# A shared expert moved into the router's stage, and the weighing of six expert rows split between TensorE and VectorE

## Chip, cores and metric

One NeuronCore of a Trainium2 chip runs the whole program: four layers on 2048 tokens of width 256, in one launch. The metric is the device time of an execution in microseconds. Engines are named as in the profile: PE is TensorE, DVE VectorE, ACT ScalarE, POOL GpSimd, SP SyncE; PEld is TensorE's loading of weights.

## What is computed

The last layer, the one that the change touches, is a mixture of 64 experts with a shared expert beside them. Cut to what matters:

```
router_logits = x @ gate_w.T
topk_w, topk_idx = jax.lax.top_k(softmax(router_logits), 6)
topk_w = topk_w / jnp.sum(topk_w, axis=-1, keepdims=True)
combine = jnp.sum(one_hot(topk_idx, 64) * topk_w[..., None], axis=1)
h = silu(jnp.einsum('th,eih->tei', x, experts_w1))        # 64 experts, 256 -> 176
y = jnp.einsum('tei,ehi->teh', h, experts_w2)             # 176 -> 256
routed_out = jnp.einsum('teh,te->th', y, combine)
g, u = jnp.split(x @ shared_gate_up.T, 2, axis=-1)        # shared expert, 256 -> 352
shared_out = silu(g) * u @ shared_down.T
x = layernorm(x + routed_out + shared_out)
```

All of it is float32. Two layers of attention, retention and feed-forward run ahead of it (0 to 808 us) and are not changed.

## The kernel before

The tokens lie in SBUF as 16 tiles of 128 tokens: `x` with tokens on the partitions, `x_t` turned. `moe` calls three stages one after the other, each a block of its own in which every engine runs a list of instructions written out by hand, with waits on semaphores between them. A block ends when every engine has drained; a barrier and the clearing of the semaphores follow.

**`route`** (the router's stage). TensorE makes the logits (L1555). VectorE takes the six best per token, the softmax (with ScalarE's Exp, L1593), and marks the chosen experts in bf16 (L1624 to L1631, two SBUF tiles each). TensorE ranks the tokens within each expert (L1565 to L1570), VectorE works out the place of every choice (L1663 to L1673, products and reductions in turn), and 96 pairs of one-hot tiles follow, one for each token tile and choice: VectorE writes the high part and every second low part, GpSimd the other low parts (L1547), into rings of 16, and TensorE multiplies them (L1582). From the sums VectorE makes the lists of tokens and destinations. `x` is copied to HBM as `x_rows` (L1502).

**`experts`.** 159 steps over padded tiles of 128 tokens that share an expert. GpSimd gathers the rows with indirect DMAs (L1745); TensorE turns them, multiplies by the expert's up and down weights (L1786, L1795); ScalarE copies and applies Silu; VectorE masks and adds into `sums` (L1861), a ring of 70 tiles; GpSimd scatters the results to `y_rows` in HBM (L1750), ordered by choice and token. At the end GpSimd waits for all scatters.

**`combine`** (the last stage). SyncE loads the shared weights, then for each token tile the six expert rows of its tokens (L1897, 768 KB), into a ring of eight buffers. TensorE makes the shared expert's gate and up products (L1920) for a chunk of four tiles in three units, ScalarE applies Silu (L1948), VectorE multiplies the two (L1959, `fuse_shared`), TensorE makes the down product per tile (L1930). VectorE adds six weighed rows per tile (L1969, `gather`, six dependent multiply-adds), then the down product (L612, `close`), takes the statistics (L620, L623), and scales (L640) after GpSimd's power (L632). VectorE's order is written by hand:

```
fuse_shared(0)
gather(0)
for c in range(NCH):
    if c + 1 < NCH: fuse_shared(c + 1)
    close(c)
    if c + 1 < NCH: gather(c + 1)
    if c >= 1: norm_scale(dve, norm, c - 1)
norm_scale(dve, norm, NCH - 1)
```

The functions that the change touches, with the line numbers of the profile:

## Time and profile before

| | us |
|---|---|
| median of three timed runs (lowest, highest) | 1390.11 (1385.1, 1393.1) |
| the profiled execution | 1385.97 |
| its span in the trace | 1384.3 |
| PE busy | 1118.1 (81% of the span) |
| DVE busy | 860.3 (62%) |
| ACT busy | 592.3 (43%) |
| POOL busy | 571.1 (41%) |

By stage, in the trace's time: the layers ahead to 808, the router's stage to 908, the experts to 1247, the last stage to the end. A row of a group or of the timeline names the line, the engine, the operation, the tile written and the tiles read, and how many; "busy" sums durations, so pipelined instructions can sum to more than the time that they took from first to last. What stands behind an arrow released the instruction from its wait. The granted clock is a share of 2.4 GHz. An f32 product counts as two records on PE.

### The profile page before, as it was taken

The numbers are of one execution on the slowest core, as the hardware profiler recorded it, in microseconds if no ns is written. First come the engines' busy times: TensorE is split into PE (matmuls) and PEld (weight loads), VectorE is DVE, ScalarE is ACT, GpSimd is POOL, SyncE is SP. The second block draws the span as 40 slices with busy tenths as digits, with TensorE's granted clock in tenths as the row PEclk, the third lists the DMA queues.
The fourth block names the chain that finished last, engine by engine and source line by source line (L and its number), as shares of the span: only waits on it lengthen the run. The fifth ranks groups of instructions, "written<-read, shape, count | busy, mean of one in ns | idle before, by whom it ended". The sixth has DMA issues, their size and how long they took to land. (4 is left out here: it accounts for less than half of the span.)

```text
span 1384.3 us, 20820 instructions
## 1 busy us (share of the span) xinstructions
PE 1118.1 (81%) x6214; PEld 644.7 (47%) x6214; DVE 860.3 (62%) x1630; ACT 592.3 (43%) x1210; POOL 571.1 (41%) x569
## 2 busy tenths in 40 slices
PE   5499999999999958898989651669999899985573
PEld 2252222222222234556546440258988788872342
DVE  6399999999999556644645638943333322221756
ACT  1127777777777815551235210035555444430000
POOL 6000546756445636773220010854445765550000
PEclk9789999999999979999999865569999999997876
DMA  4980413432400040000000010058898888876511
GB/s 131 188 170 9 91 22 46 60 38 30 57 9 14 10 160 1 1 1 0 1 1 1 0 63 0 1 161 241 248 244 242 252 257 256 266 229 218 159 38 45
DMA packets 128365, 137.17 MB, mean 99 GB/s; under 512 B 47414, under 2 KB 99350, under 8 KB 128191
## 3 DMA queue, kind: packets, MB, share of 16 engines
q1 hardware_dynamic: 118767, 110.42, 32.2%
q0 software_dynamic: 9216, 25.18, 5.7%
q8 instruction: 51, 0.84, 0.3%
q14 instruction: 59, 0.48, 0.1%
q10 hardware_dynamic: 272, 0.26, 0.1%
HBM read 109.06 MB, written 24.12 MB: 96 GB/s over the span
## 5 line engine op out<-in xcount | busy, mean ns | idle before, releaser
L495 ACT ACTIVATE l_ret_store<-attn_st 128x512 f32<-128x512 f32 x512 | 280.1, 598 | 103.2 <-PE attn_st L406 93.3
L519 DVE TENSOR_REDUCE attn_neg<-attn_mx 128x8 f32<-128x1024 f32 x256 | 299.6, 1204 | 12.9 <-PE attn_mx L386 11.7
L1861 DVE SCALAR_TENSOR_TENSOR exp_sums<-exp_y_ps,moe_mask,exp_sums 128x256 f32 x159 | 77.0, 484 | 203.7 <-PE exp_y_ps L1795 100.4
L406 PE MATMUL attn_st<-attn_q_st,attn_k_st 128*128 128x512 bf16 x512 | 174.1, 384 | 2.9 <-ACT l_ret_store L495 2.1
L1786 PE MATMUL exp_h_ps<-exp_xt,exp_w 128*88 128x128 f32 x1272 | 170.1, 277 | 7.2 <-DMA exp_w<-in_w 6.5
L386 PE MATMUL attn_mx<-attn_k_st,attn_q_st 96*128 96x512 bf16 x512 | 156.3, 387 | 14.5 <-DVE attn_neg L519 14.2
L1795 PE MATMUL exp_y_ps<-exp_w,exp_ht 96*128 96x256 f32 x636 | 164.4, 381 | 0.0
L1786 PEld LDWEIGHTS exp_h_ps<-exp_xt,exp_w 128*88 128x88 f32 x1272 | 148.6, 159 | 22.3 <-DMA exp_w<-in_w 18.8
L418 PE MATMUL attn_o<-l_ret_store,l_ret_tab 128*32 128x512 f32 x1024 | 136.4, 605 | 0.8 <-ACT l_ret_store L495 0.8
L1750 POOL DMA_INDIRECT y_rows<-exp_sums,moe_dst_i x96 | 93.4, 973 | 78.3 <-DVE exp_sums L1861 70.7
L1745 POOL DMA_INDIRECT exp_rows<-x_rows,moe_tok_i x96 | 91.6, 955 | 79.4 <-PE exp_xt_ps L1775 63.7
L406 PEld LDWEIGHTS attn_st<-attn_q_st,attn_k_st 128*128 128x128 bf16 x512 | 48.3, 97 | 155.9 <-ACT l_ret_store L495 114.6
L1795 PEld LDWEIGHTS exp_y_ps<-exp_w,exp_ht 96*128 96x128 f32 x636 | 108.7, 191 | 8.8
L1828 ACT ACTIVATE exp_ht<-exp_h_ps 88x256 f32<-88x256 f32 x159 | 60.4, 380 | 95.6 <-PE exp_h_ps L1786 95.5
L278 POOL CAST attn_neg_parts<-attn_neg 128x128 bf16<-128x128 f32 x16 | 4.6, 289 | 210.4 <-DVE attn_neg L519 210.4
L1822 ACT ACTIVATE exp_xt<-exp_tiles 128x256 f32 x159 | 66.2, 417 | 58.4 <-issue 57.7
L386 PEld LDWEIGHTS attn_mx<-attn_k_st,attn_q_st 96*128 96x128 bf16 x512 | 48.8, 99 | 67.5 <-DVE attn_neg L519 28.6
L1814 ACT ACTIVATE exp_tiles<-exp_xt_ps 128x256 f32<-128x256 f32 x96 | 36.7, 382 | 96.6 <-PE exp_xt_ps L1775 96.6
L354 PE MATMUL attn_st<-keep_x_t,l0b_front 128*128 128x512 f32 x64 | 35.4, 713 | 33.9 <-DVE l0b_front L505 26.7
L632 POOL TENSOR_TENSOR comb_ln_rstd<-comb_ln_var,keep_neg_half 128x4 f32<-128x4 f32 x4 | 4.8, 1197 | 128.4 <-DVE comb_ln_var L625 73.1
L1775 PE MATMUL exp_xt_ps<-keep_ident,exp_rows 128*128 128x128 f32 x192 | 39.0, 285 | 20.7 <-DMA exp_rows<-x_rows,moe_tok_i 20.4
L1547 POOL TENSOR_SCALAR route_hot_low<-route_iota,route_low 128x128 f16<-128x128 bf16 x48 | 31.1, 665 | 59.7 <-DVE route_high L1673 59.7
(275 smaller groups left out, 1795.4 us busy)
## 6 DMA issues: line engine op xcount, KB each, us to landing
exp_w<-in_w SPq DMA_DIRECT2D x318, 176.0 KB
comb_got<-y_rows SPq DMA_DIRECT2D x16, 768.0 KB, 6.7
parts<-l0b_front SPq DMA_DIRECT2D x32, 192.0 KB, 9.8
attn_k_st<-parts SPq DMA_DIRECT2D x48, 128.0 KB, 7.2
attn_q_st<-parts SPq DMA_DIRECT2D x48, 128.0 KB, 7.8
l_ret_tab<-in_tables SPq DMA_DIRECT2D x4, 1024.0 KB, 11.3
keep_x_t<-in_x_t SPq DMA_DIRECT2D x4, 512.0 KB
keep_x<-in_x SPq DMA_DIRECT2D x1, 2048.0 KB, 14.9
```

The costliest lines, as they stand in the source:

```text
L386: mm = pe.matmul(bank[:, half * CH:(half + 1) * CH], q, k_st[g % BUFS][0:STACK, h, half * CH:(half + 1) * CH], start=True, stop=True)
L406: pe.matmul(st_ps[n % BANKS][:], k_st[g % BUFS][:, h, kt * P:(kt + 1) * P], q_st[g % BUFS][:, h, c * CH:(c + 1) * CH], start=True, stop=Tr ...
L418: mm = pe.matmul(o_ps[32 * h:32 * h + 32, :], v_st[:, b, kt, head + h], probs[s % 2][:, h], start=True, stop=True)
L495: act.activation(probs[s % 2][:, h], st_ps[n % BANKS][:], ACT.Exp, scale=SCALE0).then_inc(exp_done, 1)
L519: dve.tensor_reduce(neg[m % 2][:, i], mx_ps[slot["score", n] % 2][:].rearrange("p (j k) -> p j k", k=P), AX.X, ALU.max, negate=True).then_ ...
L1745: pool.indirect_dma_start(rows[t % RB][:], None, a["x_rows"], bass.IndirectOffsetOnAxis(ap=tok_i[:, t:t + 1], axis=0)).then_inc(rows_in[t ...
L1750: pool.indirect_dma_start(a["y_rows"], bass.IndirectOffsetOnAxis(ap=dst_i[:, t:t + 1], axis=0), sums[:, t % RING], None).then_inc(y_out[t ...
L1786: mm = pe.matmul(h_ps[b % 2][0:HALF, j * P:(j + 1) * P], w1[n][:, k, j], xt[b % XB][:, 0, k], start=(k == 0), stop=(k == KT - 1))
L1795: mm = pe.matmul(y_ps[b % 2][:, 0:E], ht[b % 2][:, j], w2[b % B][:, j], start=(j == 0), stop=(j == 1))
L1822: act.activation(xt[b % XB][:], tiles[:, bass.ds(at, 1)], ACT.Copy).then_inc(xt_in, 1)
L1828: act.activation(ht[b % 2][0:HALF], h_ps[b % 2][0:HALF, 0:2 * P].rearrange("p (j t) -> p j t", j=2), ACT.Silu).then_inc(h_in, 1)
L1861: dve.scalar_tensor_tensor(out=sums[:, bass.ds(at, 1)], in0=y_ps[b % 2][:, 0:E].unsqueeze(1), scalar=mask[:, b:b + 1], in1=sums[:, bass.ds ...
```

## The change

The shared expert goes into `route`, the rest of `combine` to the end of the block of `experts`, and `combine` is deleted.

- In `route` SyncE loads the shared weights between `w_r` and the copy of `x`. TensorE makes 12 units of gate and up products (`shared_up`), five after the logits, two after the ranking, five ahead of the one-hot products; and 16 down tiles (`shared_down`), three ahead of the one-hot products, one before every eighth of them from the 16th on, three behind. A down tile also takes in `x` through the identity, so that ScalarE's copy of it replaces `x`. ScalarE applies Silu and copies the up product to SBUF; GpSimd multiplies the two.
- In `experts` SyncE, after the last weights, waits for the scatters and loads all 16 tiles of expert rows into the memory of `tiles` and `sums`, with no ring. ScalarE makes 64 diagonal matrices from the identity and the weights (four choices of each tile). TensorE sums four of six choices per tile with these (`s_ps`, four banks); VectorE adds the other two, then TensorE's sum, takes the statistics tile by tile and scales chunk by chunk, the last chunks of three tiles and one. The ring of gathered rows grows from 8 to 9.

The diff, with the deleted `combine` and unchanged patterns left out:

```diff
+TAKEN = range(TOP - 4, TOP)
+NORM = ((0, 4), (4, 8), (8, 12), (12, 15), (15, 16))
...
 def route(nc, a, keep):
...
         def _(sp):
             sp.dma_start(w_r[:], a["w_router"].rearrange("(k p) n -> p k n", p=P)).then_inc(w_r_in, 16)
+            sp.dma_start(w_up[:], a["w_sh_up"].rearrange("(k p) n -> p k n", p=P)).then_inc(sh_in, 16)
+            for m, width in enumerate(SH_TILES):
+                sp.dma_start(w_down[0:width, m], a["w_sh_down"][m * P:m * P + width]).then_inc(sh_in, 16)
             sp.dma_start(a["x_rows"].rearrange("(t p) n -> p t n", p=P), x[:]).then_inc(x_out, 16)
...
         def _(pool):
+            for n in range(UNITS):
+                width = SH_TILES[n % ST]
+                pool.wait_ge(silu, n + 1)
+                pool.wait_ge(u_in, n + 1)
+                pool.tensor_tensor(sh_h[n // ST][0:width, n % ST], sh_gate[n % 2][0:width], sh_up[n % 2][0:width],
+                                   ALU.mult).then_inc(fuse, 1)
             pool.wait_ge(split, 1)
...
         def _(pe):
+            def shared_up(n):
+                width, at = SH_TILES[n % ST], slice(n // ST * CH, (n // ST + 1) * CH)
+                for j, (bank, free, done) in enumerate(((g_ps, silu, gated), (u_ps, u_in, upped))):
+                    if n:
+                        pe.wait_ge(free, n)
+                    for k in range(KT):
+                        col = j * SHARED + n % ST * P
+                        mm = pe.matmul(bank[0:width, :], w_up[:, k, col:col + width], x_t[:, k, at],
+                                       start=(k == 0), stop=(k == KT - 1))
+                    mm.then_inc(done, 1)
+
+            def shared_down(t):
+                if t >= 3:
+                    pe.wait_ge(sh_kept, t - 2)
+                pe.wait_ge(u_in, UNITS)
+                pe.wait_ge(fuse, (t // TC + 1) * ST)
+                out = s_ps[t % 3][:, 0:E]
+                pe.matmul(out, ident[:], x[:, t], start=True, stop=False)
+                for m, width in enumerate(SH_TILES):
+                    mm = pe.matmul(out, sh_h[t // TC][0:width, m, t % TC * P:(t % TC + 1) * P], w_down[0:width, m],
+                                   start=False, stop=(m == ST - 1))
+                mm.then_inc(sh_made, 1)
...
+            for n in range(5):
+                shared_up(n)
             pe.wait_ge(consts, 14)
             pe.wait_ge(vc, A_VC)
...
+            shared_up(5)
+            shared_up(6)
             pe.matmul(m_ps[:, 0:(TOP - 1) * FULL], zeros[:, 0:P], zeros[:], start=True, stop=False)
...
+            for n in range(7, UNITS):
+                shared_up(n)
+            for n in range(3):
+                shared_down(n)
             for n, (t, k) in enumerate(pairs):
+                if n >= HOTS and n % 8 == 0:
+                    shared_down(n // 8 + 1)
                 pe.wait_ge(hot_in, n + 1)
...
+            for t in range(len(pairs) // 8 + 1, NT):
+                shared_down(t)
...
         def _(act):
+            for n in range(UNITS):
+                width = SH_TILES[n % ST]
+                act.wait_ge(gated, n + 1)
+                if n >= 2:
+                    act.wait_ge(fuse, n - 1)
+                act.activation(sh_gate[n % 2][0:width], g_ps[0:width, :], ACT.Silu).then_inc(silu, 1)
+                act.wait_ge(upped, n + 1)
+                act.activation(sh_up[n % 2][0:width], u_ps[0:width, :], ACT.Copy).then_inc(u_in, 1)
+            act.wait_ge(x_out, 16)
+            for t in range(NT):
+                act.wait_ge(sh_made, t + 1)
+                act.activation(x[:, t], s_ps[t % 3][:, 0:E], ACT.Copy).then_inc(sh_kept, 1)
...
 def experts(nc, a, keep):
-        B, RB, YB, XB, LEAD = 5, 8, 8, 2, 6
+        B, RB, YB, XB, LEAD = 5, 9, 8, 2, 6
...
         def _(sp):
...
+            sp.wait_ge(xt_in, STEPS)
+            for n in range(YB):
+                sp.wait_ge(y_out[n], 16 * len(range(n, FULL, YB)))
+            for t in range(NT):
+                sp.dma_start(got[t], a["y_rows"].rearrange("(k t p) n -> t p k n", k=TOP, p=P)[t]).then_inc(got_in[t], 16)
+            for a0, a1 in NORM:
+                sp.wait_ge(norm["normed"], a1)
+                sp.dma_start(a["out"].rearrange("(t p) n -> p t n", p=P)[:, a0:a1], x[:, a0:a1]).then_inc(stored, 16)
+            sp.wait_ge(stored, 16 * len(NORM))
...
         def _(pe):
...
+            for t in range(NT):
+                if t >= 4:
+                    pe.wait_ge(norm["summed"], t - 3)
+                pe.wait_ge(got_in[t], 16)
+                for i, k in enumerate(TAKEN):
+                    pe.wait_ge(diag_in, t * len(TAKEN) + i + 1)
+                    mm = pe.matmul(s_ps[t % 4][:, 0:E], diag[t * len(TAKEN) + i], got[t][:, k],
+                                   start=(i == 0), stop=(k == TOP - 1))
+                mm.then_inc(weighed, 1)
...
         def _(act):
...
+            act.wait_ge(turned, FULL)
+            for n in range(len(TAKEN) * NT):
+                if n == EARLY:
+                    for m in range(YB):
+                        act.wait_ge(y_out[m], 16 * len(range(m, FULL, YB)))
+                t, k = n // len(TAKEN), TAKEN[n % len(TAKEN)]
+                act.activation(diag[n], ident[:], ACT.Copy, scale=weight[:, t, k:k + 1]).then_inc(diag_in, 1)
...
         def _(dve):
...
+            def total(t):
+                dve.wait_ge(got_in[t], 16)
+                for k in range(TOP - 4):
+                    if k:
+                        dve.wait_ge(added, t * 2 + k)
+                    op = dve.scalar_tensor_tensor(x[:, t], got[t][:, k], weight[:, t, k:k + 1], x[:, t], ALU.mult, ALU.add)
+                    op.then_inc(added, 1)
+                dve.wait_ge(added, (t + 1) * (TOP - 4))
+                dve.wait_ge(weighed, t + 1)
+                norm_add(dve, norm, t, s_ps[t % 4][:, 0:E])
...
+            for n, (a0, a1) in enumerate(NORM):
+                for t in range(a0, a1):
+                    total(t)
+                    measure(t)
+                dve.wait_ge(norm["aggr"], a1)
+                dve.tensor_scalar(norm["var"][:, a0:a1], norm["mv"][:, a0:a1, 1], EPS, None,
+                                  ALU.add).then_inc(norm["var_in"], 1)
+                if n:
+                    scale(n - 1)
+            scale(len(NORM) - 1)
```

How the change stands in the engines' lists, at two places. The first is TensorE in the router's stage, where the one-hot products (into `route_m` and `route_t`) begin. Before, behind the ranking:

```order
L1568 MATMUL route_m<-route_ones,route_sums 64x1
L1570 MATMUL route_t<-route_below,route_count 128x128
L1572 MATMUL route_m<-route_zeros 128x480
L1574 MATMUL route_b<-route_spread,route_ones_f 128x320
L1582 MATMUL route_m<-route_hot_high,route_hot_low 128x96 x5
L1582 MATMUL route_t<-route_hot_high,route_hot_low 128x96
```

Of the change, from its last up unit (`route_g`, `route_u`) on; `sh_h` is the fused tile, and banks `s`, `g`, `u` take the down tiles in turn:

```order
L1581 MATMUL route_g<-keep_x_t,route_w_up 96x512 x2
L1581 MATMUL route_u<-keep_x_t,route_w_up 96x512 x2
L1591 MATMUL route_s<-keep_x,keep_ident 128x256
L1593 MATMUL route_s<-route_w_down,route_sh_h 128x256 x3
L1591 MATMUL route_g<-keep_x,keep_ident 128x256
L1593 MATMUL route_g<-route_w_down,route_sh_h 128x256 x3
L1591 MATMUL route_u<-keep_x,keep_ident 128x256
L1593 MATMUL route_u<-route_w_down,route_sh_h 128x256 x3
L1637 MATMUL route_m<-route_hot_high,route_hot_low 128x96 x5
L1637 MATMUL route_t<-route_hot_high,route_hot_low 128x96
```

Five up units and three down tiles now stand between the product into `route_b` and the first one-hot product.

The second place is VectorE in the last stage. Before, one chunk's fuses and multiply-adds, then the next chunk's fuses and the first chunk's closing:

```order
L1959 TENSOR_TENSOR comb_sh_h<-comb_u,comb_sh_gate 96x512
L1969 SCALAR_TENSOR_TENSOR keep_x<-comb_got,moe_weight,keep_x 128x256 x24
L1959 TENSOR_TENSOR comb_sh_h<-comb_u,comb_sh_gate 128x512 x2
L1959 TENSOR_TENSOR comb_sh_h<-comb_u,comb_sh_gate 96x512
L612 TENSOR_TENSOR keep_x<-comb_y,keep_x 128x256 x4
L620 BN_STATS comb_ln_stats<-keep_x 128x6 x4
L623 BN_AGGR comb_ln_mv<-comb_ln_stats 128x2 x4
L625 TENSOR_SCALAR comb_ln_var<-comb_ln_mv 128x4
```

Of the change, the last tile of the second chunk and the start of the third (`exp_tiles` is the memory that holds the loaded rows, `exp_h_ps` one of the four banks of weighed sums):

```order
L1988 SCALAR_TENSOR_TENSOR keep_x<-exp_tiles,moe_weight,keep_x 128x256 x2
L612 TENSOR_TENSOR keep_x<-exp_h_ps,keep_x 128x256
L1996 BN_STATS exp_ln_stats<-keep_x 128x6
L1998 BN_AGGR exp_ln_mv<-exp_ln_stats 128x2
L2011 TENSOR_SCALAR exp_ln_var<-exp_ln_mv 128x4
L2003 TENSOR_SCALAR keep_x<-keep_x,exp_ln_mv,exp_ln_rstd 128x256 x4
L1988 SCALAR_TENSOR_TENSOR keep_x<-exp_tiles,moe_weight,keep_x 128x256 x2
```

The fuses are gone from VectorE, each tile has two multiply-adds in place of six, and a tile's add and statistics stand right behind them.

## Rows read from the trace of the kernel before

**Rows 1.** Windows: start:end, length, busy PE, PEld, DVE, ACT, POOL; clock, DMA share, GB/s

```profile
795.00:800.00 5.00, 3.37 (x16) 2.63 (x15) 2.82 (x11) 0.96 (x2) 1.01 (x1) 0.99 0.01 2
...
808.20:845.50 37.30, 13.92 (x64) 13.73 (x65) 20.51 (x82) 1.48 (x3) 3.06 (x14) 0.50 0.18 58
...
871.60:908.00 36.40, 23.95 (x96) 9.98 (x96) 35.15 (x153) 0.00 (x0) 31.08 (x48) 0.50 0.00 1
908.00:1247.20 339.20, 312.23 (x2100) 273.82 (x2100) 106.03 (x262) 161.56 (x415) 185.03 (x192) 0.97 0.83 245
...
1275.30:1384.30 109.00, 62.22 (x167) 35.33 (x165) 69.67 (x174) 5.37 (x9) 4.79 (x4) 0.77 0.28 90
```

**Rows 2.** Groups by line, 1240 to the end: busy, mean ns | idle before, releaser

```profile
L1969 DVE SCALAR_TENSOR_TENSOR keep_x<-comb_got,moe_weight,keep_x 128x256 f32<-128x256 f32 x96 | 45.4, 483 | 8.4
...
L1959 DVE TENSOR_TENSOR comb_sh_h<-comb_u,comb_sh_gate 128x512 f32<-128x512 f32 (+1 forms) x12 | 8.0, 686 | 38.9 <-PE comb_u L1920 38.9
...
L612 DVE TENSOR_TENSOR keep_x<-comb_y,keep_x 128x256 f32<-128x256 f32 x16 | 6.7, 424 | 17.1 <-PE comb_y L1930 17.1
L620 DVE BATCH_NORM_STATS2 comb_ln_stats<-keep_x 128x6 f32<-128x256 f32 x16 | 5.6, 412 | 0.0
```

**Rows 3.** Timeline of the last stage: start, us, engine, line, operation

```profile
1262.13 3.78 PE L1920 MATMUL comb_g<-keep_x_t,comb_w_up 128*128 128x512 f32 x4 [18.80 <-DMA comb_w_down<-in_w_sh_down]
...
1267.62 1.88 PE L1920 MATMUL comb_g<-keep_x_t,comb_w_up 128*128 128x512 f32 x4
...
1269.34 1.88 PE L1920 MATMUL comb_u<-keep_x_t,comb_w_up 128*128 128x512 f32 x4
...
1275.30 13.43 DVE L1969 SCALAR_TENSOR_TENSOR keep_x<-comb_got,moe_weight,keep_x 128x256 f32<-128x256 f32 x24
...
1292.91 5.61 PE L1930 MATMUL comb_y<-comb_w_down,comb_sh_h 128*128 128x256 f32 x24
...
1369.72 5.49 PE L1930 MATMUL comb_y<-comb_w_down,comb_sh_h 128*128 128x256 f32 x12 [14.76 <-DVE keep_x L612]
```

**Rows 4.** Timeline and lines L1704, L1897: the way from the experts to the loads

```profile
1244.70 0.97 POOL L1750 DMA_INDIRECT y_rows<-exp_sums,moe_dst_i  x1 [0.30 <-issue]
...
L1704 POOLq DRAIN x1: 7738/7738/7738, 1247.4 to 1247.4; - x1
...
1257.89 56.68 SPq L1897 DMA_DIRECT2D comb_got<-y_rows  x16
...
DMA to landing us min/median/max: 4.6/6.7/12.0
```

**Rows 5.** Windows: eight loads of expert rows in flight

```profile
1265.00:1270.00 5.00, 5.00 (x12) 2.24 (x11) 0.69 (x1) 1.06 (x2) 0.00 (x0) 0.89 1.10 349
```

**Rows 6.** Timeline: the end, last aggregates and scalings

```profile
1376.97 0.36 DVE L623 BATCH_NORM_AGGREGATE comb_ln_mv<-comb_ln_stats 128x2 f32<-128x6 f32 x4
...
1377.44 2.83 DVE L640 TENSOR_SCALAR keep_x<-keep_x,comb_ln_mv,comb_ln_rstd 128x256 f32<-128x256 f32 x8
```

**Rows 7.** Groups by line: a ScalarE pass over 128x128 f32 in SBUF

```profile
L484 ACT ACTIVATE attn_wj<-attn_gap 128x128 f32<-128x128 f32 x16 | 4.8, 302 | 0.0
```

**Rows 8.** Timeline of the router's stage: Exp, VectorE's running sums, GpSimd's one-hot tiles

```profile
829.56 0.28 ACT L1593 ACTIVATE route_expo<-route_expo 128x96 f32<-128x96 f32 x1 [4.98 <-DVE route_expo L1616]
...
841.84 3.58 DVE L1631 TENSOR_TENSOR route_sums<-route_sums,route_member 128x64 bf16<-128x64 bf16 x16
...
871.78 31.08 POOL L1547 TENSOR_SCALAR route_hot_low<-route_iota,route_low 128x128 f16<-128x128 bf16 x48 [59.68 <-DVE route_high L1673]
```

**Rows 9.** Timeline near 20 us, GpSimd beside VectorE; group of GpSimd's two-tile products

```profile
17.49 8.08 POOL L266 TENSOR_SCALAR_AFFINE_SELECT attn_k_st<-attn_k_st 32x4096 bf16<-32x4096 bf16 x2
...
21.91 4.20 DVE L510 TENSOR_TENSOR l0b_front<-l0b_front 128x512 bf16<-128x512 f32 x1
...
27.21 0.69 DVE L510 TENSOR_TENSOR l0b_front<-l0b_front 128x512 bf16<-128x512 f32 x1
...
L742 POOL TENSOR_TENSOR l0b_front<-l0b_front,l0b_pv_t 128x512 f32<-128x512 f32 x8 | 9.3, 1157 | 4.0 <-ACT l0b_pv_t L841 3.1
```

More of the change, by code:

```diff
@@ L1718, in experts @@
         y_ps = [ps(f"y_ps{i}") for i in range(2)]
+        s_ps = xt_ps + h_ps
+        diag_in, weighed = sem("diag_in"), sem("weighed")
+        norm = norm_parts((sb, ps, lambda n: sem("ln_" + n)), keep, turn=False)
+        added, stored = sem("added"), sem("stored")
+        got_in = [sem(f"got_in{t}") for t in range(NT)]
         w_in = [sem(f"w_in{i}") for i in range(B)]
@@ L1998, in moe @@
         experts(nc, a, keep)
-        combine(nc, a, keep)
 def program(nc, a, out, stages=9):
```

155 lines of the change are left out of this document (41 added, 114 removed).

## The prediction

> **What bounds the kernel now.** I read the windows by stage first, then the last stage by line and in order of time, then the two stages that would lend it room. The router's stage (808 to 908) leaves TensorE mostly idle and at a granted clock of 0.50, that is 1.2 GHz; the experts (908 to 1247) keep TensorE busy 312 of 339 us; the last stage (1275 to the end) keeps VectorE busy 70 of 109 us and moves 90 GB/s [rows 1]. So the experts are TensorE's and the change leaves their loop alone; what it can win lies in the last stage.
>
> There VectorE is the bound, but not by its busy time alone. It spends 45 us on 96 multiply-adds, one for each tile and choice, and waits 38.9 us for the shared expert's up product before it can fuse and 17.1 us for its down product before it can add [rows 2]. TensorE in turn waits for VectorE's fuses, so the two take turns. A chunk of 24 multiply-adds runs 13.43 us, 0.56 each [rows 3].
>
> The stage also begins late. The last scatter is issued at 1244.7; at 1247.4 GpSimd has seen all of them land and starts the drain that closes the experts' block, which takes 7.74 us; only then come the barrier and the shared weights, and the first load of expert rows goes out at 1257.9 [rows 4]. While eight such loads are in flight the DMA moves 349 GB/s [rows 5].
>
> **The last stage after the change.** SyncE waits for the scatters itself, inside the experts' block, so the 16 loads start when they have landed, near 1247.4; nothing else is queued behind that wait. A load took at least 4.6 us from issue to landing [rows 4]: first tile at 1252.0. All 16 are 12.6 MB; at 349 GB/s that is 36.1 us, 2.3 us a tile, the last near 1286.
>
> VectorE per tile: two multiply-adds at 0.56 = 1.12; the add of the weighed sum and the statistics, 0.424 and 0.412 [rows 2], each with the 0.08 us that a dependent instruction waited (0.56 against a duration of 0.483) = 0.99; the aggregate 0.09 (four in 0.36 [rows 6]). That is 2.20, times 16 = 35.2 us. Scaling is 0.35 a tile (eight in 2.83 [rows 6]); 12 tiles of it lie ahead of the last statistic: 4.2. Four variances ahead of the last: 0.8, at an estimated 0.2. Together 40.2 us, a little above the DMA's 36, so VectorE stays the bound, narrowly.
>
> TensorE per tile: four products of 128x256 f32, 8 records. At 2.4 GHz 24 records took 5.61 us, so 1.9; at 1.2 GHz 12 took 5.49, so 3.7 [rows 3]. TensorE has then been idle for some 9 us, and it ran at 1.2 GHz behind such gaps: VectorE stalls 3.7 - 1.1 = 2.5 us on the first tile and about 0.7 on the second. Later it needs 1.9 of every 2.5 us, which kept the clock up elsewhere (0.99 at 3.4 of 5 us busy [rows 1]), and hides under VectorE. ScalarE's 64 diagonals at 0.30 [rows 7] are 1.2 us a tile; 16 of them are made while the scatters still land. Hidden; without that cover four would cost 1.2 us once.
>
> Before, the last aggregate ends at 1377.3 and the span 7.0 us later [rows 6]; with one tile in place of four to scale, 3 x 0.35 less: 5.9. Sum: 1252.0 + 3.2 + 40.2 + 5.9 = 1301.3 against 1384.3, **83.0 us less**.
>
> One cost can come back: the 7.74 us drain. If its length counts from its start, it now stands at the program's end: up to 7.7 us more. If it merely waits out the last scatter, it lies under 50 us of other work. I take nothing and keep 7.7 for the range.
>
> **The router's stage.** Moved here are 12 up units (g and u, four records each), 16 down tiles with x itself added by the identity (8 records), 24 + 16 ScalarE passes, 12 fuses that go from VectorE to GpSimd, and four loads on SyncE ahead of the copy of x to HBM. Those four delay that copy by their 1.06 MB, some 3 us at 349 GB/s; the first that waits for it is ScalarE's copy of the first down tile, 50 us later: nothing.
>
> TensorE: logits end near 824. Unit 0 runs at 1.2 GHz (3.78 us for four records), later ones at 2.4 (1.72 from start to start, so 3.4 a unit [rows 3]). Unit 1 waits for ScalarE's Silu of unit 0, which stands behind the Exp at 829.6 [rows 8] and a table load: near 832. Four units more end at 845.5; the ranking products wait for VectorE until 845.4 [rows 8]. Just in time: 0 to +2 us, and +13.6 if all five units ran at 1.2 GHz.
>
> GpSimd: a 128x512 product of two tiles took 1.16 us [rows 9], so 12 are 13.9 us beside VectorE's chain, which is this stage's path. The trace shows that this isn't free: a VectorE operation of two SBUF tiles, issued at 21.9 under a GpSimd operation that ran on to 25.6, took 4.20 us and ended with it; the next took 0.69 [rows 9]. Five fuses fall before 851, where VectorE runs two-tile operations back to back: 5 x 1.16 = 5.8. Later it alternates two-tile products with reductions of one tile, of which I charge about 1. VectorE's chain is then some 6.5 us late.
> The Trainium skill (SBUF — State Buffer, Who interferes with whom) says that a VectorE instruction with two SBUF inputs and a GpSimd one that reads SBUF exclude each other, and the later one blocks fully; the trace agrees with its 4.20 us. Were the port merely shared, this term would be near 1 and the forecast 5 us lower.
>
> The one-hot phase: in it GpSimd and VectorE both ran without a gap, 96 one-hot pairs in 31 us [rows 8]. TensorE must first do five more units (17 us) and three down tiles (5.7); GpSimd its last fuse. Counted from the late chain, TensorE starts the pairs near 887 rather than 872, VectorE has by then filled its ring of 16 (5 us ahead), so the phase ends some 11 us late. Inside it one down tile stands between every 8 pairs: 1.9 + 8 x 0.1 = 2.7 us (0.1 is an estimate: a pair's weights alone took 0.104 at 1.2 GHz, 9.98 us for 96 [rows 1]; I count as much again for its columns, and halve it) against VectorE's 2.6 for 8 pairs, even. Three down tiles remain at the end, 5.7 us beside VectorE's closing 4.2: +1.5.
> The stage is late by 5 us (no blocking) to 14 (all of it); I take **+11**, nearer the upper end because the 4.20 us row shows blocking.
>
> **Sum.** 1384.3 - 83.0 + 11 = 1312.3 span, plus the 1.7 us that lay around it: 1314.0, against the profiled execution's 1385.97. That execution lies 4 us under the median of the three timed runs and is one of four; their joint median is 1388.0, so I add 2: **1316 us**.
>
> **Rivals.**
> - *TensorE stays at 1.2 GHz in the last stage.* For: it is idle ahead of it and waits for DMA. Against: 0.99 at two thirds busy. 16 x 3.7 = 59 in place of 43: +16, 1332.
> - *DMA is the bound.* For: the experts' stage moved 245 GB/s, not 349. Against: the same loads ran at 349. 12.6 MB at 245 is 51.4 us, the end near 1308: +7, 1323.
> - *The one-hot phase starves at 1.2 GHz.* For: the clock was 0.50 through the whole stage. Against: 512-column products that began at 1262 had it at 0.89 over 1265 to 1270 [rows 3, 5]. A group of 8 pairs would cost 3.7 + 1.6 to 2.6 against 2.6, ten times: +27 to +37, up to 1353.
> - *Slower than before: 16 loads at once choke.* One mechanism, in the queue of the expert rows: before kept at most eight in flight. From 1247.4 on, the loads may take 116 us before the gain is gone, which is below 108 GB/s. The stage's mean of 90 GB/s [rows 1] would give 140 us and 1410. Against: that mean is VectorE's pace; where the loads were let go they made 349.
> - *The change doesn't do what it says:* the four products and VectorE's two alternate after all, because each add waits for its own tile's sum. 16 x (1.9 + 2.2) in place of 38: +27, 1343. Against: TensorE may run four banks ahead.
>
> **Chances.** Forecast, 0.62; clock in the last stage, 0.11; DMA, 0.12; one-hot phase, 0.08; alternating, 0.05; choked, 0.02. Faster by over 0.5% (what a measurement of this kernel can just tell from no change), 0.97; within it, 0.01; slower, 0.02. The range: below, a route stage of only +4, no stall of TensorE and the forecast's added 2 us not needed: 1316 - 7 - 3 - 2 = 1304, less a microsecond or two of the terms' own error, 1302. Above, the DMA and the clock case, or drain and route at their ends (1316 + 8 + 3), with a little over: 1336. Left out are the alternating case, the choke, and most of the one-hot case.
>
> **What would show it.** Right: the first load of rows issued within 1 us of the last scatter's landing; VectorE's last stage some 43 us with no gap over 3 us past the second tile; its two-tile operations in the router's stage stretched to 1.2 us and over five or more times; the experts' stage at 339 us. Wrong: TensorE's clock at 0.50 beyond the third tile; VectorE waiting for loads; a drain of 6 us or more at the end; the router's stage past 925 or before 911.

## The result, and the profile after

The changed kernel takes **1323.36 us** (median of 10 runs, 1318.65 to 1329.76) against 1391.51 (10 runs, 1385.1 to 1395.49): ratio 0.9516, 95% interval 0.9494 to 0.9538, 68 us faster. Forecast were 1316 and a range of 1302 to 1336. Its profiled execution took 1323.72 us, with a span of 1322.0.

The stages of both traces can be cut at three instructions that both have: the start of ScalarE's first copy of the logits, GpSimd's first gather of expert rows, and the issue of the last scatter. One profile of each would mislead, so the second ones (runs b0 and a0 below) stand beside them:

```
us                              before        before again   after         after again
to the first copy of logits     817.15        818.89         820.42        820.91
router: to the first gather      91.67         91.69         103.37        103.51
experts: to the last scatter    335.88        342.30         340.64        344.84
last stage: to the end          139.60        139.52          57.57         58.24
span                           1384.3        1392.4         1322.0        1327.5
```

The two stages that the change touches repeat within a microsecond, and they are the whole result: -82.0 and +11.7, together -70.3. The other two, which the change leaves as they are but for a ninth row buffer, wander by 4 and 9 us from one of these executions to the next; in the profiles of this pair the changed kernel had the longer ones, which is why the spans differ by 62 us only.

The last stage of the changed kernel, timeline (start, us, engine, line, operation, count, and in brackets the idle time before with what ended it):

```profile
1264.43 0.97 POOL L1844 DMA_INDIRECT y_rows<-exp_sums,moe_dst_i  x1 [0.30 <-issue]
...
1266.92 19.71 SPq L1828 DMA_DIRECT2D exp_tiles<-y_rows  x11
...
1271.84 1.00 DVE L1988 SCALAR_TENSOR_TENSOR keep_x<-exp_tiles,moe_weight,keep_x 128x256 f32<-128x256 f32 x2 [8.09 <-DMA exp_tiles<-y_rows]
...
1272.05 5.68 PE L1914 MATMUL exp_xt_ps<-exp_tiles,exp_rows 128*128 128x256 f32 x16 [8.99 <-ACT exp_sums L1958]
...
1275.91 0.42 DVE L612 TENSOR_TENSOR keep_x<-exp_xt_ps,keep_x 128x256 f32<-128x256 f32 x1 [3.07 <-PE exp_xt_ps L1914]
...
1281.36 1.97 PE L1914 MATMUL exp_xt_ps<-exp_tiles,exp_sums 128*128 128x256 f32 x8 [0.18 <-issue]
1283.61 1.97 PE L1914 MATMUL exp_xt_ps<-exp_tiles,exp_sums 128*128 128x256 f32 x8 [0.28 <-issue]
...
1306.26 1.97 PE L1914 MATMUL exp_h_ps<-exp_sums 128*128 128x256 f32 x8 [0.19 <-issue]
...
1308.77 1.38 DVE L2003 TENSOR_SCALAR keep_x<-keep_x,exp_ln_mv,exp_ln_rstd 128x256 f32<-128x256 f32 x4
...
1312.01 0.18 DVE L1998 BATCH_NORM_AGGREGATE exp_ln_mv<-exp_ln_stats 128x2 f32<-128x6 f32 x1
...
1312.30 1.37 DVE L2003 TENSOR_SCALAR keep_x<-keep_x,exp_ln_mv,exp_ln_rstd 128x256 f32<-128x256 f32 x4
```

The first load goes out 2.5 us after the last scatter, where before it was 13.2 [rows 4], and its tile is there 4.9 us later. VectorE then loses 3.07 us to TensorE's first tile, which ran at 1.2 GHz (granted clock 0.50 from 1272.0 to 1275.8). From the fifth tile on (1281.36) TensorE starts a tile every 2.26 us and needs 1.97 for it: it follows the loads. The last tile starts at 1306.26; VectorE is done with it only at 1312.19, 6 us later, since it is behind. The windows show the same (start:end, length, busy PE, PEld, DVE, ACT, POOL; clock, DMA share, GB/s), beside [rows 1, 5]:

```profile
1272.00:1277.00 5.00, 4.95 (x14) 4.07 (x15) 1.82 (x6) 5.00 (x19) 0.00 (x0) 0.59 1.10 349
1277.00:1290.00 13.00, 11.95 (x52) 9.10 (x50) 12.09 (x34) 4.07 (x14) 1.12 (x1) 1.00 1.10 348
1290.00:1300.00 10.00, 8.37 (x35) 6.18 (x35) 9.37 (x27) 0.00 (x0) 1.24 (x1) 1.00 1.10 348
```

The granted clock is back at 1.00 from the third tile on, VectorE is busy 9.4 of 10 us, and the DMA moves 348 GB/s all the while. The 16 loads are not in flight together, though nothing in the program holds them back. SyncE's issues, ns shortest/median/longest:

```profile
L1828 SPq DMA_DIRECT2D exp_tiles<-y_rows x11: 396/2170/2631, 1266.9 to 1284.5; - x11
L1828 SPq DMA_DIRECT2D exp_sums<-y_rows x5: 2076/2171/2631, 1286.7 to 1295.4; - x5
```

The first three issues take about 0.5 us each, the fourth 1.8, and from the fifth on SyncE is held some 2.2 us at each. With 10.5 us from issue to landing and a load landing every 2.26, about five are in flight at a time. The kernel before was no different: its fourth issue took 3.8 us and the eighth went out only at 1271.2, so the window of [rows 5], 1265 to 1270, does not show eight in flight.

By line, from the last scatter to the end, to be held against [rows 2] (busy, mean ns | idle before, releaser):

```profile
L1988 DVE SCALAR_TENSOR_TENSOR keep_x<-exp_tiles,moe_weight,keep_x 128x256 f32<-128x256 f32 x22 | 10.4, 473 | 8.5 <-DMA exp_tiles<-y_rows 8.1
L1996 DVE BATCH_NORM_STATS2 exp_ln_stats<-keep_x 128x6 f32<-128x256 f32 x16 | 6.8, 427 | 0.5
L2003 DVE TENSOR_SCALAR keep_x<-keep_x,exp_ln_mv,exp_ln_rstd 128x256 f32<-128x256 f32 x16 | 5.5, 407 | 0.0
...
L612 DVE TENSOR_TENSOR keep_x<-exp_xt_ps,keep_x 128x256 f32<-128x256 f32 x8 | 3.4, 424 | 3.3 <-PE exp_xt_ps L1914 3.1
```

VectorE's waits of 38.9 and 17.1 us for the shared expert are gone. What is left is 8.1 for the first load and 3.1 for the first tile's products. But the end is late. The waits at the block's end, line L1773, name engine, length in ns and start:

```profile
L1773 POOLq DRAIN  x1: 8533/8533/8533, 1312.4 to 1312.4; - x1
L1773 DVEq DRAIN  x1: 568/568/568, 1313.2 to 1313.2; - x1
L1773 SPq DRAIN  x1: 7/7/7, 1316.5 to 1316.5; - x1
```

SyncE has seen the last output land by 1316.5; GpSimd's drain, begun at 1312.4, holds the program until 1321.0. Before, it stood in the middle with 7.74 us [rows 4].

The router's stage, VectorE and GpSimd:

```profile
834.08 7.97 DVE L1693 TENSOR_TENSOR route_chosen<-route_iota,route_best_f 128x1024 bf16<-128x1024 bf16 x6
842.09 1.37 DVE L1696 COPY route_member<-route_chosen 128x1024 bf16<-128x1024 bf16 x1
843.49 4.54 DVE L1698 TENSOR_TENSOR route_member<-route_member,route_chosen 128x1024 bf16<-128x1024 bf16 x5
848.07 5.48 DVE L1700 TENSOR_TENSOR route_sums<-route_sums,route_member 128x64 bf16<-128x64 bf16 x16
...
877.34 2.14 DVE L1736 TENSOR_TENSOR route_pick<-route_place,route_chosen 128x1024 f32<-128x1024 f32 x1
879.52 1.22 DVE L1737 TENSOR_REDUCE route_slot<-route_pick 128x16 f32<-128x1024 f32 x1
880.77 1.13 DVE L1738 CAST route_slot_i<-route_slot 128x96 int32<-128x96 f32 x1
```

GpSimd in the same stretch, one of its products and then its one-hot tiles:

```profile
877.14 1.26 POOL L1563 TENSOR_TENSOR route_sh_h<-route_sh_gate,route_sh_up 128x512 f32<-128x512 f32 x1 [2.17 <-ACT route_sh_up L1658]
...
885.25 30.77 POOL L1569 TENSOR_SCALAR route_hot_low<-route_iota,route_low 128x128 f16<-128x128 bf16 x48
```

The running sums (L1700) took 3.58 before [rows 8]; they and the lines ahead of them each carry 0.9 to 1.1 us more for every GpSimd product that fell beside them. A product of VectorE that starts 0.2 us behind GpSimd's (877.34 behind 877.14) takes 2.14 in place of 1.23; the reduction behind it keeps its 1.22. GpSimd starts its 48 one-hot tiles when its own last product is done, 2.4 us after VectorE's `split` (the signal that what the tiles are made from is ready). That product waits for the last of TensorE's up units. All in all the one-hot tiles start 10.2 us later after the first copy of the logits than before (64.8 in place of 54.6), run as long (30.77 us, [rows 8] 31.08), and leave 7.8 us of the stage behind them in place of 6.0.

### The profile page after: what moved, and what is told of

It reads as the page before. It is cut to its first block and busy times, and to the rows that moved or that the text cites. A ratio compares the mean times of both kernels' runs of the same rounds, so it can differ in the third digit from the quotient of the medians.

```text
span 1322.0 us, 21094 instructions
## 1 busy us (share of the span) xinstructions
PE 1138.8 (86%) x6374; PEld 666.5 (50%) x6374; DVE 833.6 (63%) x1555; ACT 624.6 (47%) x1302; POOL 588.6 (45%) x582
## 5 line engine op out<-in xcount | busy, mean ns | idle before, releaser
L386 PE MATMUL attn_mx<-attn_k_st,attn_q_st 96*128 96x512 bf16 x512 | 156.3, 387 | 14.5 <-DVE attn_neg L519 14.2
L1873 PE MATMUL exp_xt_ps<-keep_ident,exp_rows 128*128 128x128 f32 x192 | 39.1, 286 | 16.8 <-DMA exp_rows<-x_rows,moe_tok_i 16.7
L535 DVE STREAM_TRANSPOSE l0b_pv_t<-attn_o 128x512 f32<-128x512 f32 x64 | 45.0, 704 | 12.9 <-PE attn_o L418 12.7
L535 DVE STREAM_TRANSPOSE keep_x_t<-attn_o 128x512 f32<-128x512 f32 x64 | 45.0, 703 | 6.9 <-PE attn_o L418 6.8
L418 PEld LDWEIGHTS attn_o<-l_ret_store,l_ret_tab 128*32 128x32 f32 x1024 | 20.2, 108 | 52.9 <-issue 45.4
```

What stands on the lines that cost most here:

```text
L386: mm = pe.matmul(bank[:, half * CH:(half + 1) * CH], q, k_st[g % BUFS][0:STACK, h, half * CH:(half + 1) * CH], start=True, stop=True)
L418: mm = pe.matmul(o_ps[32 * h:32 * h + 32, :], v_st[:, b, kt, head + h], probs[s % 2][:, h], start=True, stop=True)
L535: dve.transpose(pv_t[u % 2][:, kt].rearrange("p n d -> p (n d)"), o_ps[:]).then_inc(pv_kept, 1)
```

## The experiments

Times are medians; the stages are of each run's trace, cut as above. The kernel before ran at 1387.8 to 1389.7 beside them.

```
                        time      router   experts   last stage   of it: first multiply-add   from there
                                                                  to the last aggregate       to the end
after                   1323.36   103.37   340.64    57.57        40.35                        9.81
e1 root not on GpSimd   1322.07   103.67   343.42    54.60        41.84                        5.48
e2 no products          1320.87    95.63   341.24    57.49        40.36                        9.83
e3 VectorE sums         1343.32   102.67   340.57    80.29        63.29                        9.76
e4 block of its own     1325.39   102.64   337.72    62.54        40.41                        5.02
s1 shared expert alone  1347.83   103.91   343.31    84.32        63.32                        5.04
e5 TensorE kept busy    (1319.4)  103.85   340.77    57.21        40.24                        9.80
e6 scaling on ScalarE   1313.06   102.66   341.60    50.25        37.71                        5.26
e7 products held        (1317.5)  100.10   343.96    58.14        41.13                        9.84
e8 e5, e6, e7 together  1307.92   100.10   342.01    50.08        37.54                        5.26
```

In brackets: a single run. The stages of a run are from one profile; two profiles of the changed kernel (after and a0) differ by 0.7 us in the last stage and by 0.8 up to its last aggregate.

**e1: the inverse root taken from GpSimd.**

```
-            for n, (a0, a1) in enumerate(NORM):
-                pool.wait_ge(norm["var_in"], n + 1)
-                pool.tensor_tensor(norm["rstd"][:, a0:a1], norm["var"][:, a0:a1], norm["half"][:, a0:a1],
-                                   ALU.pow).then_inc(norm["rstd_in"], 1)
...
+                act.activation(norm["var"][:, a0:a1], norm["var"][:, a0:a1], ACT.Sqrt).then_inc(root_in, 1)
...
+                dve.reciprocal(norm["rstd"][:, a0:a1], norm["var"][:, a0:a1]).then_inc(norm["rstd_in"], 1)
```

> Theory: the 8.5 us drain of GpSimd at the end counts from the moment its program ends (1312.4), whatever else has long landed. With the inverse root taken on ScalarE and VectorE, GpSimd's program ends when the last scatter has landed, some 2.5 us after its issue; the drain of 7.7 to 8.5 us then lies under the 45 us of the last stage, and the span ends with the last output's landing: 4 to 5 us earlier than the changed kernel (1319 in place of 1323.4; from the issue of the last scatter to the end 53 in place of 57.6). Rival: the drain waits for what the core still has in flight and ends with it wherever it starts: within 1 us of the changed kernel, and a drain of about 50 us in the trace.

The drain now stands where GpSimd's program ends, and its length is close to what it was in the middle of the kernel before (7.74):

```profile
L1773 POOLq DRAIN  x1: 7820/7820/7820, 1264.5 to 1264.5; - x1
```

From the end of VectorE's scaling to the end it is 3.6 us in place of 8.3: the drain cost 4.7. Some 1.9 of it come back, so the stage is 3.0 us shorter, less than the 4 to 5 expected: the five reciprocals and the way over ScalarE take part of that, and 0.9 is VectorE's waits for TensorE's tiles, 4.0 us in place of 3.1, which the second profile of the changed kernel has too. The time itself (ratio 0.9517, 0.9498 to 0.9535) can't show it: the interval is 5 us wide. The rival falls: the drain has a length of its own.

**e4: the last stage in a block of its own.** The loads, TensorE's sum, the diagonals and the norm move into a function behind the experts, with tiles of their own.

```
         experts(nc, a, keep)
+        combine(nc, a, keep)
```

> Nothing left out: the last stage in a block of its own behind the experts' one, as before the change, with tiles of its own; the shared expert still in the router's stage, four of six choices still summed by TensorE. Theory: the loads then wait for the drain and the barrier, 13.2 us after the last scatter's issue in place of 2.5, 10.7 us more; but the drain at the end has no scatters behind it and is short again (1.3 us), 4.5 us less: 6 us more than the changed kernel (5 to 8), 1329. Rival: the drain at the end stays at 8 us: 10 to 11 us more. If the drain's place were worth nothing: 0.

First load 11.4 us after the last scatter (2.5 in the changed kernel), a drain of 7.82 us between the blocks, and one of 0.75 at the end, by the lines that close them:

```profile
L1773 POOLq DRAIN  x1: 7820/7820/7820, 1259.1 to 1259.1; - x1
...
L1938 POOLq DRAIN  x1: 754/754/754, 1314.2 to 1314.2; - x1
```

The stage is 5.0 us longer than in the changed kernel (expected 5 to 8), ratio 0.9552 (0.9515 to 0.9589), an interval of 10 us in which this can't be seen. By the stage the merged blocks save 9.7 us up to the first multiply-add (8.9 of them up to the first load), and lose 4.8 again at the end.

**e3: VectorE adds all six choices**, in the experts' block.

```
-TAKEN = range(TOP - 4, TOP)
+TAKEN = ()
...
-                for k in range(TOP - 4):
+                for k in range(TOP):
```

> Nothing left out: VectorE adds all six choices, TensorE and ScalarE have no part in the sum; the shared expert stays in the router's stage and the last stage in the experts' block. Theory: VectorE is the bound of the last stage. Four multiply-adds more a tile at 0.50, one add of 0.46 less, is 1.54 x 16 = 24.6 us more; TensorE's stall of 3.1 us on the first tile goes: 21.5 us more than the changed kernel (18 to 24), 1345, so that TensorE's part is worth some 22 of the 68 us. Rival: the loads set the pace of 2.2 us a tile and VectorE has room under them: 15 us more or less.

22.7 us more in the stage, 63.29 for VectorE in place of 40.35, ratio 0.9664 (0.9640 to 0.9687). As the theory had it; the rival with 15 or less falls.

**s1: the shared expert's move without the merged blocks and TensorE's sum.** e4 and e3 together: a block of its own, six multiply-adds a tile on VectorE. The loads without a ring, the statistics tile by tile and the last groups of three tiles and one stay as in the changed kernel.

> Nothing left out; of the change only the move of the shared expert into the router's stage: the last stage in a block of its own behind the experts' one, VectorE adds all six choices. Theory: the parts add up. From the changed kernel's last stage of 57.6, 5.0 for the block of its own (e4) and 22.7 for VectorE's sum (e3): 85.3 us (83 to 87), the router's stage 102.6 to 104 as in the changed kernel; 1351 in all, so that the move alone is worth 40 to 43 of the 68 us. Rival: the loads, which in e4 go out 8.9 us later and meet a VectorE that needs them more slowly, hide the block's cost: 80 to 82 us.

84.3 us, and 1347.83 in all, ratio 0.9695 (0.9656 to 0.9734). On its chip before ran at 1389.34 and the changed kernel at 1322.47: the move, with what stays beside it, is worth 41.5 us, its router's stage already paid, and the other two parts 25.4. In the last stage the first multiply-add stands 16.0 us behind the last scatter in place of 30.6, the last aggregate 63.3 us behind that in place of 102.0, and the end 5.0 in place of 6.9. The shortening of the end is not the move's, as nothing of the shared expert stands there. What the loads without a ring give was not tried by itself; it can't be much here, where VectorE takes some 4 us a tile and a load can land every 2.26.

**e2: GpSimd's products left out.** The down product then reads Silu of the gate alone, so this kernel computes something else.

```
-            for n in range(UNITS):
-                width = SH_TILES[n % ST]
-                pool.wait_ge(silu, n + 1)
-                pool.wait_ge(u_in, n + 1)
-                pool.tensor_tensor(sh_h[n // ST][0:width, n % ST], sh_gate[n % 2][0:width], sh_up[n % 2][0:width],
-                                   ALU.mult).then_inc(fuse, 1)
...
-                act.activation(sh_gate[n % 2][0:width], g_ps[0:width, :], ACT.Silu).then_inc(silu, 1)
+                act.activation(sh_h[n // ST][0:width, n % ST], g_ps[0:width, :], ACT.Silu).then_inc(silu, 1)
```

> Left out: the shared expert's product of gate and up (the down product reads Silu of the gate alone), so GpSimd has nothing to do between the constants and the one-hot tiles. Theory: GpSimd's 12 products hold up VectorE (4.9 us of stretched operations up to the running sums, 3.1 after) and then start the one-hot tiles late. Without them VectorE's operations go back to their lengths of before (the six comparisons 6.9, the copy 0.43, the sums 3.6 us), VectorE then waits for TensorE's five units at the ranking, and the first gather comes 6 us earlier (4 to 8) after the logits than in the changed kernel: about 1317. Rival: TensorE's 12 units and 16 down tiles set the end of the stage: 0 to 2 us earlier, 1322.

VectorE's timeline of e2 in the router's stage:

```profile
832.59 6.90 DVE L1684 TENSOR_TENSOR route_chosen<-route_iota,route_best_f 128x1024 bf16<-128x1024 bf16 x6
839.53 0.43 DVE L1687 COPY route_member<-route_chosen 128x1024 bf16<-128x1024 bf16 x1
839.99 3.60 DVE L1689 TENSOR_TENSOR route_member<-route_member,route_chosen 128x1024 bf16<-128x1024 bf16 x5
843.62 3.58 DVE L1691 TENSOR_TENSOR route_sums<-route_sums,route_member 128x64 bf16<-128x64 bf16 x16
...
868.69 1.22 DVE L1727 TENSOR_TENSOR route_pick<-route_place,route_chosen 128x1024 f32<-128x1024 f32 x1
...
871.21 0.21 DVE L1729 CAST route_slot_i<-route_slot 128x96 int32<-128x96 f32 x1
```

Every stretched operation is back at its length; the sums end 28.3 us after the logits, as before the change, and the stage is 7.7 us shorter (expected 4 to 8). What remains of it over the kernel before, 4.0 us, is TensorE's: its units and down tiles around the one-hot pairs. GpSimd stops 3.1 us for TensorE's first pairs, and 1.8 us more lie behind its last tile, against 1.0 by which the tiles start earlier than before. The time moved by less: 1320.87, ratio 0.9508 (0.9488 to 0.9528, which is 1318.5 to 1324.1) against the 1316 or so that the stage would give. Why the four runs don't show it is open; the untouched stages wander by as much.

**e7: GpSimd's first five products held** until VectorE's running sums are made.

```
+                if n == 0:
+                    pool.wait_ge(vc, A_VC)
```

and six buffers for `sh_gate` and `sh_up` in place of two.

> Nothing left out; GpSimd's first five products of gate and up are held until VectorE's running sums are made, with six buffers a side in place of two. Theory: what stretches VectorE is a GpSimd product beside it, wherever it stands; up to the running sums VectorE has its lengths of before (4.9 us less: sums at 28.3 after the first logits in place of 33.1), and TensorE's ranking is then due 2 us later, when its five units are done; behind them five products of 1.26 fall on VectorE's small operations and on some 3 us in which it waits for TensorE, and cost 2 to 4 there. The router's stage is 100 to 102.5 us in place of 103.4. Rival: the small operations are not held up at all (they are too short, or read PSUM): 98.5 to 99.5.

100.1 us, 3.3 less than the changed kernel, and the gain splits as expected: the sums end 4.9 us earlier, and the way from there to `split` takes 3.4 longer, as the five products now fall there and VectorE waits 1.0 us more for TensorE's ranking. Stretched among them are one on integers (0.55 for 0.20), the conversion at the end, and those with two tiles in SBUF, such as these two, from VectorE's timeline of e7:

```profile
847.14 1.17 DVE L1711 TENSOR_TENSOR route_leaves<-route_ends_i,route_iota 128x64 f32<-128x64 int32 x1
...
850.37 1.67 DVE L1722 TENSOR_TENSOR route_passed<-route_past,route_size 128x126 f32<-128x126 f32 x2
```

They took 0.23 and 0.62 before. The remaining gain is that GpSimd's last product is done when `split` comes, so the one-hot tiles start at once.

**e5: TensorE kept busy ahead of its first tile.**

```
+            for _ in range(18):
+                pe.matmul(s_ps[3][:, 0:E], ident[:], x_t[:, 0, 0:E], start=True, stop=True)
```

> Nothing left out; 18 products of 128x256 whose result nobody reads are added ahead of TensorE's first weighed tile, while the loads land. Theory: the 3.1 us for which VectorE waits on the first tile come from the clock of 1.2 GHz after TensorE's pause. With the products the first tile takes 1.9 us in place of 3.8, VectorE waits some 1 us, and the last stage is 2 to 2.5 us shorter (55 to 55.5 in place of 57.6). Rival: the wait comes from ScalarE's diagonals (the trace names them as what ended TensorE's wait): no gain, 57 to 58.

The timeline of e5 at the first two tiles:

```profile
1267.56 1.01 DVE L1990 SCALAR_TENSOR_TENSOR keep_x<-exp_tiles,moe_weight,keep_x 128x256 f32<-128x256 f32 x2 [7.85 <-DMA exp_tiles<-y_rows]
1267.58 1.99 PE L1916 MATMUL exp_xt_ps<-exp_tiles,exp_rows 128*128 128x256 f32 x8 [0.78 <-DMA exp_tiles<-y_rows]
1269.68 0.42 DVE L612 TENSOR_TENSOR keep_x<-exp_xt_ps,keep_x 128x256 f32<-128x256 f32 x1 [1.11 <-PE exp_xt_ps L1916]
...
1270.28 1.99 PE L1916 MATMUL exp_xt_ps<-exp_tiles,exp_rows 128*128 128x256 f32 x8 [0.71 <-DMA exp_tiles<-y_rows]
```

The theory held for the stall and failed for the time. The first tile took 1.99 us and VectorE waited 1.11 in place of 3.07, at a granted clock of 1.00 in place of 0.50; so the clock had been the cause, and the ScalarE that the trace of the changed kernel names there only happened to end a pass at that moment. But the stage is 57.2 us, 0.4 less, which two profiles of one kernel differ by as well. With the stall gone TensorE waits for the second tile's load, and VectorE waits with it, 0.70 us there and some 0.27 on most tiles up to the eighth. Its waits for TensorE come to 3.2 us in all, against 3.1 in the changed kernel: the loads come every 2.26 us, and VectorE, which takes 2.03 for a tile as long as it has none to scale, makes up the stall within the first eight.

**e6: scaling on ScalarE**, on top of e1.

```
-                    dve.tensor_scalar(x[:, t], x[:, t], norm["mv"][:, t, 0:1], norm["rstd"][:, t:t + 1],
-                                      ALU.subtract, ALU.mult).then_inc(norm["normed"], 1)
+                dve.scalar_tensor_tensor(norm["var"][:, a0:a1], norm["mv"][:, a0:a1, 0], -1.0,
+                                         norm["rstd"][:, a0:a1], ALU.mult, ALU.mult).then_inc(shift_in, 1)
...
+                    act.activation(x[:, t], x[:, t], ACT.Identity, bias=norm["var"][:, t:t + 1],
+                                   scale=norm["rstd"][:, t:t + 1]).then_inc(norm["normed"], 1)
```

`var` is overwritten with minus mean times rstd; VectorE does this for a group behind the first sum of the next one, and no longer behind its last.

> Nothing left out; as e1, and ScalarE also does the 16 scalings (0.345 us each on VectorE). Theory: VectorE is the bound of the last stage and the loads leave it only 4 us of room (the last tile lands some 39 us after the first load's issue; VectorE's last aggregate ends at 45.3). VectorE sheds 12 x 0.345 = 4.1 us ahead of its last statistic, the end behind it grows by half a microsecond: last stage 50 to 51 us (57.6 in the changed kernel, 54.6 in e1). Rival: the loads are the bound already: the last stage stays at 53.5 to 55, as in e1.

50.25 us and 1313.06, ratio 0.9456 (0.9411 to 0.9501). VectorE's part falls by 4.1 us against e1, as worked out. So VectorE with its scalings had been the bound, with the loads right behind it.

**e8: e6, e5 and e7 together; a0 and b0: the two kernels again.**

> Nothing left out; e6 (root and scaling on ScalarE), e5 (TensorE kept busy ahead of the first tile) and e7 (first five products held) together. Theory: with the scalings gone VectorE needs 2.03 us a tile against the loads' 2.26, so now the loads set the pace from the first tile to the last, and the first tile's stall, which cost nothing in the changed kernel, costs what VectorE cannot make up: last stage 48.5 to 49 us (50.25 in e6, 57.6 in the changed kernel), VectorE from its first multiply-add to the last aggregate 36 us = 15 x 2.26 + 2.1. The router's stage 100 us as in e7 (103.4). Together 11 to 12 us under the changed kernel: 1312, ratio to it 0.991. Rival: VectorE stays the bound, the stall is made up again: 50 to 50.5 us.

> The changed kernel as it is, beside e8 on the same chip: 1323 (1320 to 1327), router's stage 102.5 to 104, last stage 57.2 to 58, the experts anywhere from 337 to 344.

> The kernel before, profiled a second time. Its first profiled execution (1385.97) was 5.5 us under its median, that of the changed kernel at its median; between the two the experts' stage, which the change leaves alone, is 4.8 us longer, and the stages ahead 3.3. Theory: that is the spread between executions: a second profile of before near its median of 1391 has the experts (first gather to the issue of the last scatter) at 338 to 342 and the first logits at 818 to 821. Rival: the changed kernel's ninth row buffer or its layout makes the experts slower: before has 335 to 337 again, against 340.6, 343.4, 341.2, 340.6 and 337.7 in the five profiles with the change so far. The router's stage (first logits to first gather) 91.7 and the last stage 139.6 again, within 0.5, either way.

e8 takes 1307.92 us, ratio 0.9406 (0.9377 to 0.9435) to the kernel before, 14.5 us under the changed kernel on the same chip (1322.47) and faster than both. The stages account for 11.6 of them (router 3.4, last stage 8.2 against a0), the rest is spread. Its last stage, though, is 50.1 and not 48.5 to 49: keeping TensorE busy gave nothing here either. Its last tile, from the timelines of TensorE and VectorE:

```profile
1299.04 1.97 PE L1914 MATMUL exp_h_ps<-exp_sums 128*128 128x256 f32 x8 [0.20 <-issue]
...
1300.16 1.00 DVE L1995 SCALAR_TENSOR_TENSOR keep_x<-exp_sums,moe_weight,keep_x 128x256 f32<-128x256 f32 x2
...
1302.26 0.18 DVE L2005 BATCH_NORM_AGGREGATE exp_ln_mv<-exp_ln_stats 128x2 f32<-128x6 f32 x1
```

The rows of e8 and e6 put that start 38.9 and 39.1 us behind the first load, the changed kernel's 39.3: the loads' pace in all three. From it to the last aggregate e6 and e8 need 3.4 us where I had 2.1, since VectorE is still 1.1 us at the tile before and then has that group's root to finish; the changed kernel needed 5.9. So in e6 the loads were the bound already, and e8 had nothing left to win. The rival's time came true, but not its reason: I had made the end behind the last tile 1.3 us too short.

b0 has its experts' stage at 342.3 and a0 at 344.8. The kernel before alone differs by 6.4 us between two profiles, so the 4.8 us between the first two need no ninth row buffer to explain them; a cost of 2 or 3 us of that buffer is not excluded.

## Why the prediction was right, and where it was not

The forecast of 1316 lay 7 us under the median, in the range, and the mechanism was the predicted one in the main. One step failed, the drain, and the last stage came out right because two errors of its sum cancelled. Step by step:

- *Loads at the scatters' landing, first tile 4.6 us on:* 2.5 us after the last scatter's issue (2.7 predicted) and 4.9. As said.
- *VectorE 40.2 us and TensorE's stall 3.2 on top, 43.4 to the last aggregate:* 40.35. The excess of 3.1 is the tile: 2.03 in place of 2.20 without scaling, 2.7 us over 16 tiles. The stall came at the size forecast (3.07), and in the changed kernel VectorE works from there to the end, but the sum was wrong to take it as an extra: **without the stall (e5) VectorE waits as long for the loads**, 3.2 us in place of 3.1. "VectorE stays the bound, narrowly" holds for the whole (e6, e3). For the first eight tiles, which it takes at 2.03 us against the loads' 2.26, it does not.
- *The drain: "I take nothing".* **This step failed.** The drain counts from its start, 7.8 us, and came back at the end, one of the signs that I had listed as wrong. It cost 4.7 us (8.33 from VectorE's last scaling to the end against 3.59 in e1), so the end behind the last aggregate was 9.8 and not 5.9. The term put at nothing measured 4.7; the range had kept 7.7 for it.
- *Sum of the last stage, -83.0:* -82.0. Not a confirmation of the terms: 3.1 too much for VectorE, 3.9 too little for the end. That they meet within a microsecond is luck.
- *DMA 36 us at 349 GB/s:* 348 from 1272 on. The rival of 16 loads choking at once was not put to the test, since about five were in flight at a time. Nor were there eight in the kernel before, as the prediction reads [rows 5].
- *The clock returns by the third tile; TensorE and VectorE don't take turns:* 1.00 from 1277.5 on, 1.97 of 2.26 us hidden. The one-hot phase did not starve either: the granted clock over it was 1.00 (0.50 before), and it took no longer. Those rivals did not occur.
- *The router's stage +11:* +11.7. Its terms: five products ahead of the ranking 5.8, measured 4.9 (33.1 - 28.3 us after the logits); "about 1" for the later ones, measured 3.1, since four of the seven met a product of VectorE's or the conversion and not a reduction. TensorE was just in time, VectorE's sums being the later by 2.9 us. For the one-hot phase the prediction had TensorE start the pairs late, near 887; it did (889.2, in a trace that runs 3.3 us behind), but GpSimd, which came 2.4 us after `split`, set the phase, and TensorE's start would have counted only some 1 us later, when GpSimd's part of the ring was full. Three down tiles at the end 1.5, measured 1.8. e2 shows 7.7 of it to be GpSimd's products and 4.0 TensorE's work.
The Trainium skill (SBUF — State Buffer, Who interferes with whom) says that copies and conversions can take the port shared with GpSimd too, and that a reduction on this chip never does. The trace agrees: the copy went from 0.43 to 1.37 us and the conversion from 0.21 to 1.13, while every reduction kept its 1.22.
- *The experts unchanged:* 340.6 in one profile, 335.9 to 344.8 over all thirteen; no run here shows an effect of the change on it, and one of 2 or 3 us could not be seen.
- *"I add 2" for the profiled execution's place:* it lay 5.5 us under the median of ten, so this correction was 3.5 short. With it, a microsecond from the last stage and 0.7 from the router's, the forecast would have been 1321; the remaining 2 us are within what the untouched stages wander.

Of the gain, the shared expert's move gives 41.5 (by times, s1), TensorE's sum 22 to 23 and the merged blocks 4 to 5 (by stages, e3, e4 and s1). That the move's part comes from VectorE and TensorE no longer taking turns is read from the traces, where the 38.9 and 17.1 us of waits are gone; no run took the turns alone away.

## What to carry to other kernels

Merging two blocks moves the drain of an engine, it does not remove it: let the engine with the long drain finish its program early and give its last small operations to another. Where two paces lie close (here VectorE's 2.03 us a tile without scaling and 2.4 with it, the loads' 2.26), a stall at the start is no cost if the engine is then the faster one for long enough, and speeding it up wins only down to the other pace. Work put on an idle GpSimd was paid by VectorE here, product for product, unless it fell beside reductions or VectorE's waits. Two single profiles differ by several microseconds in stages that nobody touched, so compare by stage.

## What the runs showed of the hardware

- GpSimd's drain took 7.74 to 7.82 us at the end of each program part that had issued the indirect transfers (before, e1, e4, s1, e6, e8), with all of them landed. Where the root followed them it was 8.53 and ended 7.85 us after the root. Where the block had issued none it ended 0.07 us after GpSimd's last operation, however long it was (0.75 in e4, 1.35 at the end of before, 4.8 in the router's stage, where one-hot tiles were still running). That the indirect transfers are its cause is the pattern of these rows and was not tried by itself.
- A GpSimd product of two tiles stretched one VectorE operation by 0.9 to 1.1 us when it had come first (0.3 and 0.7 where it was partly over), and was itself held when it came second: 1.81 to 1.93 us in place of 1.26.
- Loads of 768 KB issued back to back by SyncE moved 348 GB/s, one landing every 2.26 us. After the first four each issue held SyncE for some 2.2 us, and a load took 10.5 us from issue to landing (median; the first 4.9).
